# Cross-attention with two key sets: the order of the first query pack and the first heads' transfer on the SyncE queue

## The diff under test

The first high query pack waits only for the five high parts; the wait for the five low parts stands behind it, ahead of the low pack. The transfer of the first heads of the unit, which stood ahead of all packs, now stands behind the first part's two packs and ahead of the second part's. The same transfers with the same bytes are issued. The packs of the first unit, which the start-up issues, get the moved wait too.

```diff
--- before.py
+++ after.py
@@ -331,11 +331,12 @@
                 u = BATCHES * j + b
                 if a == 0:
                     sp.wait_ge(qhi_rdy, CHUNKS * (u + 1))
-                    sp.wait_ge(qlo_rdy, CHUNKS * (u + 1))
                 high, low = (words(q[a * HD:(a + 1) * HD]).rearrange("p c n -> p (c n)") for q in (q_hi, q_lo))
                 heads = slice(a * CHUNKS, (a + 1) * CHUNKS)
                 sp.dma_start(words(q_pack[0:LOROW, b, heads, :]).rearrange("p h n -> p (h n)"),
                              high[:, None, :].to_broadcast([HD, PAIRED, CHUNKS * TOK])).then_inc(packed[b], 16)
+                if a == 0:
+                    sp.wait_ge(qlo_rdy, CHUNKS * (u + 1))
                 sp.dma_start(words(q_pack[LOROW:MAXROW, b, heads, :]).rearrange("p h n -> p (h n)"), low).then_inc(packed[b], 16)
 
             def bring_max(j, b):
@@ -406,10 +407,12 @@
                     load_residual(*last_unit(j, b))
                 if more:
                     pack_last(nj, nb)
+                if more:
+                    pack(nj, nb, 0)
                 bring_heads(j, b, 0)
                 if more:
-                    for a in range(PARTS):
-                        pack(nj, nb, a)
+                    pack(nj, nb, 1)
+                    pack(nj, nb, 2)
                     bring_max(nj, nb)
                 if not more:
                     bring_early_sums()
```

## What the kernel has to compute

```python
enc, vip = ctx[:, :end_pos, :], ctx[:, end_pos:, :]        # 120 and 8 tokens
q  = heads(x @ Wq.T)
k, v   = heads(enc @ Wk.T), heads(enc @ Wv.T)
kv, vv = heads(vip @ Wk_vip.T), heads(vip @ Wv_vip.T)
out     = softmax(q @ k.T / 6) @ v
vip_out = softmax(q @ kv.T / 6) @ vv
y = out @ Wo.T + vip_out @ Wo_vip.T + x
```

## Where the time went without the edit

| what | value |
|---|---|
| time, median of 3 runs | 503.53 us (503.03 to 504.81) |
| profiled execution: its own time / its span | 499.96 us / 498.2 us |
| granted TensorE clock, mean | 0.99 |
| PE busy | 473.5 us (95%), 3460 matmuls |
| DVE / ACT / POOL busy | 347.9 (70%) / 290.6 (58%) / 286.8 (58%) us |
| DMA | 83.65 MB, mean 168 GB/s |
| chain that ended last | PE 70%, DMA 10%, DVE 6%, SPq 4%, ACT 4% |
| in it, q_pack<-rows (the maxima) | DMA 2% |

### Profiler output for the unedited kernel

One profiled execution on the slowest core, in us unless ns is written; L12 is line 12 of the kernel. 1 busy time (PEld: TensorE's weight loads), 2 busy tenths in 40 slices (PEclk: granted clock), 3 DMA queues, 4 the chain that ended last, 5 costly groups with the idle time before them and its releaser, 6 DMA issues.

```text
span 498.2 us, 10967 instructions
## 1 busy us (share of the span) xinstructions
PE 473.5 (95%) x3460; PEld 444.3 (89%) x3460; DVE 347.9 (70%) x746; ACT 290.6 (58%) x586; POOL 286.8 (58%) x249
## 2 busy tenths in 40 slices
PE   6999989999999999999999999999999999997787
PEld 5485676999999999999999999999999999997687
DVE  0445357877878686969595968778686859696773
ACT  1322377838576575848494838476665748474730
POOL 2282394756658493838474757667483938472521
PEclk9989999999999999999999999999999999999799
DMA  8996275566566656565665656665666666645324
GB/s 243 357 302 176 78 207 149 142 157 182 153 184 165 165 168 164 161 159 173 163 180 140 193 150 181 161 185 152 166 179 160 164 148 171 167 123 146 109 51 142
DMA packets 34826, 83.65 MB, mean 168 GB/s; under 512 B 4874, under 2 KB 20974, under 8 KB 34038
## 3 DMA queue, kind: packets, MB, share of 16 engines
q1 hardware_dynamic: 34806, 83.40, 60.7%
HBM read 30.68 MB, written 9.44 MB: 81 GB/s over the span
## 4 chain that ended last, share of the span: by engine, by line
PE 70%; DMA 10%; DVE 6%; SPq 4%; ACT 4%; issue 3%; POOL 2%; DVEq 0%; ACTq 0%; POOLq 0%
PE q_bank L521 22%; PE o_bank L671 20%; PE v_bank L581 10%; PE q_bank L540 6%; PE s_bank L569 5%; DMA raw_q<-in_wq_rest 3%; DMA q_pack<-rows 2%; PE o_bank L605 2%; DVE o_raw L1196 2%; DMA o_all<-o_raw 2%; DMA rows<-o_raw 1%; SPq L362 1%; PE v_bank L796 1%; PE s_bank L810 1%; PE o_bank L810 1%
## 5 line engine op out<-in xcount | busy, mean ns | idle before, releaser
L891 POOL TENSOR_TENSOR p_lo<-p_raw,p_hi 128x512 fp32r<-128x512 f32 x128 | 164.3, 1294 | 142.8 <-ACT p_hi L1017 140.5
L521 PE MATMUL q_bank<-x_hi,wq_hi 128*117 128x256 f32 (+1 forms) x400 | 114.2, 288 | 0.8 <-DVE wq_lo L1386 0.5
L1026 ACT COPY o_raw<-v_bank 46x512 f32<-46x512 f32 x128 | 72.8, 580 | 64.6 <-PE v_bank L581 62.0
L521 PE MATMUL q_bank<-x_hi,wq_lo 128*117 128x256 f32 (+1 forms) x400 | 109.5, 282 | 0.0
L1196 DVE TENSOR_TENSOR o_raw<-v_bank,o_raw 36x512 f32<-36x512 f32 x128 | 88.6, 693 | 17.5 <-ACT o_raw L1026 14.0
L1183 DVE TENSOR_REDUCE neg_max<-q_bank 128x3 f32<-128x360 f32 (+1 forms) x160 | 88.5, 553 | 12.4 <-PE q_bank L540 8.2
L671 PE MATMUL o_bank<-wo_hi,ot_hi 128*128 128x288 f32 x300 | 90.4, 301 | 0.6 <-DVE ot_hi L1263 0.6
L521 PE MATMUL q_bank<-x_lo,wq_hi 128*117 128x256 f32 (+1 forms) x320 | 90.4, 282 | 0.0
L671 PE MATMUL o_bank<-wo_lo,ot_hi 128*128 128x288 f32 x300 | 86.6, 294 | 0.0
L1016 ACT ACTIVATE p_raw<-s_bank 128x512 f32<-128x512 f32 x128 | 76.5, 598 | 12.2 <-PE s_bank L569 8.0
L581 PE MATMUL v_bank<-p_hi,v_st 128*100 128x256 f32 x256 | 69.2, 292 | 8.0 <-POOL p_lo L891 4.7
(11 more groups left out here) (154 smaller groups left out, 873.5 us busy)
## 6 DMA issues: line engine op xcount, KB each, us to landing
q_pack<-q_hi SPq DMA_DIRECT2D x48, 360.0 KB
x_raw<-in_xt SPq DMA_DIRECT2D x16, 640.0 KB, 6.8
resid<-in_x SPq DMA_DIRECT2D x16, 576.0 KB, 4.7
q_pack<-q_lo SPq DMA_DIRECT2D x48, 180.0 KB
out<-resid SPq DMA_DIRECT2D x15, 576.0 KB, 5.4
o_all<-o_raw SPq DMA_DIRECT2D x64, 128.0 KB, 2.6
o_all<-o_raw SPq DMA_DIRECT2D x48, 64.0 KB
raw_a<-in_wk SPq DMA_DIRECT2D x4, 288.0 KB, 5.2
```

The costliest lines, as they stand in the source:

```text
L521: mm = pe.matmul(bank[0:m, 0:TOK], w[0:k, kk, at:at + m], x[0:k, kk, :], start=(n == 0), stop=(n == len(terms) - 1))
L891: nc.gpsimd.tensor_tensor(p_lo[:, k % RING], p_raw[:, k % RING], p_hi[:, k % RING], ALU.subtract).then_inc(plo_rdy, 1)
L1026: nc.scalar.copy(o_raw[:, 2 * k:2 * k + 2, :], v_bank[k % 2][0:KEPT]).then_inc(kept, 1)
```

## Timing with the edit

Slower: a run takes 3.5% more time than it did.

The change made the kernel slower: 521.64 us against 503.17 us for the kernel before in the same comparison, a ratio of 1.0351 (95% interval 1.0322 to 1.038). That is 18 us; the forecast was no change that matters, 502.9 us.

What follows compares the result with a forecast made beforehand. TensorE was taken as the limit in the middle of the run, its waits bounding the gain at about 1.9 us; a third of that, about 0.6 us, off 503.5 us gave 502.9 us, range 501.4 to 504.6.

Steps and rivals of the forecast that it cites:

- no change that matters: Whole kernel: likeliest outcome, 502.9 us, range 501.4 to 504.6, chance 0.65, against 0.22 faster and 0.13 slower.
- the price of the moved issue: SyncE's queue: the first heads' issue, still 0.59 us, then stands ahead of the second pack.
- two gaps of 0.18 us: SyncE's queue around the first heads' issue: only these can be saved, at most 0.36 us a unit.
- The strongest way to the other side: Next unit's first scores: heads between the packs hold the maxima back 0.3 us in 15 units, 508 us; slower, chance 0.13.
- The bound on the gain: TensorE's waits for the maxima (1.2 us) and a low query pack (0.7 us) limit the gain to about 1.9 us.
- the heads themselves are not wanted early: First heads' transfer: they land later, but are wanted only when all sixteen heads are there; no size given.

## Looking back

### Why the prediction was wrong

The main cause: in its new place the transfer of a unit's first finished heads (128 KB) stands in SyncE's list directly behind the first two large transfers that pack the queries of the next unit. Its issue held SyncE for 2.65 us instead of 0.59 us, fewer bytes had moved by the time the row maxima were ready (143 GB/s in the 8.1 us until then, against 157 in the kernel before), and these maxima, which the first scores of the next unit need, landed on average 6.96 us after they were ready instead of 5.74 us. TensorE, which could have started those scores, waited. Moving that transfer alone, with the wait for the low parts left where it was, made the kernel slower by a ratio of 1.0549; moving the wait alone did nothing (1.0013). With the whole change in place but this transfer issued by ScalarE, the kernel took 495.5 us instead of 521.6 us, and with it one place later in SyncE's list 507.8 us.

The times below are means over every second unit from the third to the fifteenth; the landing is counted from the end of VectorE's low part of the maxima. First scores that wait for nothing start 5.80 us after it.

| place of the first heads' transfer | ratio to before | maxima land after | first scores wait | time of a unit |
|---|---|---|---|---|
| ahead of all packs (before) | 1 | 5.74 us | 0.2 us | 26.55 us |
| ahead of all packs, wait moved | 1.0013 | 5.81 us | 0.3 us | 26.67 us |
| between first and second part (the change) | 1.0351 | 6.96 us | 1.2 us | 27.70 us |
| the same, wait not moved | 1.0549 | 7.46 us | 1.8 us | 28.27 us |
| one place later, behind the second high pack | 1.0089 | 6.09 us | 0.3 us | 26.76 us |
| behind all packs, ahead of the maxima | 1.0142 | 6.60 us | 0.9 us | 26.99 us |
| behind the maxima | 1.006 | 4.94 us | 0 | 26.73 us |
| issued by ScalarE | 0.9826 | 5.24 us | 0 | 26.09 us |

(The wait is counted as how much later than 5.80 us after the maxima are ready the first scores start. The columns of waits and of unit times are over all units from the third or second on.) The change adds 1.0 us of waiting to a unit that grew by 1.15 us: over 14 units, 14 of the 18 us.

Step by step:

- **The step that failed: the price of the moved issue.** The prediction carried the heads' 0.59 us and the packs' issue times to the new order as they stood in the old one, found two gaps of 0.18 us to save, and let the maxima come at most 0.36 us a unit earlier. Those durations belonged to the place, not to the transfer. Ahead of the packs the 0.59 us lay in a gap in which SyncE had to wait for the query parts anyway: in one unit in the middle of the span the issue and the last low part both ended at 257.41. Two places on, the same transfer took 2.65 us; and the 2.93 us that the second high pack had shown before were the same hold, paid by whichever transfer came third.
- **The maxima were issued on time and landed late.** In one unit in the middle of the span their issue began 0.08 us after they were ready in the kernel before, and 0.15 us after the change (277.99 against 277.84). SyncE had come to the end of the packs 8.08 us after the last low part before and 8.19 us after the change, so its list ran hardly late. The prediction looked at that start only. Their own issue grew from 1.51 to 2.41 us, and they landed 6.95 us after they were ready instead of 5.63 us.
- **The strongest way to the other side was the right mechanism, mis-sized.** The prediction named heads that hold the maxima back by 0.3 us in each of 15 units, 508 us. The maxima came 1.2 us later, of which some 0.2 us was slack, so 1.0 us reached TensorE. The chance of 0.13 for slower was far too low for a transfer that TensorE was already seen waiting for.
- **The bound on the gain was wrong too.** The prediction read 1.9 us of waits at the first scores as all that a better list could give. With the heads issued by ScalarE a unit takes 26.09 us instead of 26.55, 6.4 us over 14 units, and the kernel 8.7 us less by the medians (6.3 us by the two profiled executions, which have the same mean clock, 0.99). TensorE's busy share hid this, as the stretch of one unit of the kernel before shows beside one of the kernel with the heads on ScalarE (columns: us, busy time of PE, PEld, DVE, ACT and POOL with the instructions, granted clock, DMA share, GB/s; PEld is TensorE's weight load):

```profile
271.17:298.05 26.88, 26.82 (x210) 26.16 (x208) 20.22 (x44) 17.10 (x35) 16.68 (x14) 1.00 0.61 165
```

```profile
268.45:294.54 26.09, 26.09 (x209) 25.94 (x208) 20.32 (x44) 17.34 (x35) 16.68 (x14) 1.00 0.62 169
```

TensorE counts as busy for 26.82 of 26.88 us, and yet the same work takes 26.09 us when nothing holds it. The records of its matmuls overlap (0.28 us long, 0.12 us apart), so a short gap between them need not show.

- **What held.** The moved wait costs nothing. That the heads themselves are not wanted early fits the list of TensorE's waits, in which the output projection waits 0.6 us in all for what is made of them, before and after; no run isolated it. TensorE's clock has no part in the loop: the granted clock is 1.00 in the unit stretches of the kernels before and after.

What the hold is. The list of SyncE's waits puts it down to VectorE: "SPq L363 <- DVE o_raw L1199", 47.2 us in all after the change. That is not the releaser. In the unit in the middle of the span, the second add, which the transfer waits for, ended at 268.00 + 0.69 = 268.69, and GpSimd's low parts of the last unit's heads, the other work it waits for, at 266.27 + 2.55 = 268.82, both ahead of the 271.05 at which the issue began. Packs that wait for no add at all are held just as long: 2.91 us with the heads one place later, 2.95 us with the wait alone moved. The Trainium skill, Perfetto Trace Analysis, DMA Instruction — HWDGE, says that the profiled window of such an instruction opens once all its semaphores are satisfied and ends when the sequencer is free again, so that it holds the wait for the descriptor generator and the generation of descriptors, and not the movement of data. By that, the 2.65 us are no semaphore wait, and the trace agrees, with the add done 2.4 us earlier. That the transfers ahead fill a queue, which then holds the next issue, fits this, but was not shown.

Why the place between the parts is the worst. While the small transfer was held, the DMA engines worked off the first packs, and when it came free, so goes the reading, they had its 128 KB in hand and not the next 360 KB, which took a further 1.15 us to issue. From 3 to 6 us after the last low part they moved 95 GB/s, against 133 with the heads one place later and 140 before. Exchanging the two neighbours took the maxima's landing from 6.96 to 6.09 us and the kernel from 521.6 to 507.8 us. The 114 KB left over, (133 - 95) x 3, are an estimated 0.53 us at the 217 GB/s of the next 3 us, and 0.85 us at the 134 GB/s that moved after the change from the moment the maxima were ready to their landing: more than half, or nearly all, of the 0.87 us. The whole stretch agrees: in the 8.1 us from the last low part to the moment the maxima were ready, in one unit of each kernel, 143 GB/s moved after the change, 157 before and 158 with the heads one place later, while SyncE came to the end of the packs 8.19, 8.08 and 8.10 us after the last low part. So the maxima are late in the main because bytes are left over ahead of them, and not because SyncE reached them late. The maxima's own longer issue (2.41 us against 1.73 us with the heads one place later) fits a queue that is fuller, but its share was not isolated. What fills the queue, its bytes, its transfers or its descriptors, is open.

The Trainium skill, DMA: Bandwidth & Descriptors, Issuing engines are not separate DMA queues, says that issuing from several engines at once saves only the sequencer's time, which it calls usually small beside the transfer. Here it counted: the move to ScalarE took the changed kernel from 521.6 us to 495.5 us with the same bytes, and a unit to 26.09 us from the 26.55 us of the kernel before, in which SyncE issues them about as early. Whether the sequencer's time or the other queue gave this, no run here separates.

### What to carry to other kernels

Price a transfer that is moved in a queue by what stands ahead of it in the new place, not by the issue time that it showed in the old one: an issue that is long in the trace may be a hold that the next transfer in that place will inherit. In a list that one engine works through in order, look for the last entry that a busy engine waits for, and keep small transfers that nobody needs soon out of the stretch ahead of it: into a gap of the list, or onto another engine's queue. Putting them behind that entry is only half an answer if the list's end is wanted too.

### What the runs showed of the hardware that was not expected

- One and the same transfer of 128 KB took 0.59 us to issue ahead of the packs, 2.65 us behind two of them, 0.97 us behind three, and 2.38 us behind all six on SyncE, and 0.55 us from ScalarE.
- In every order the issue that came third, behind the first two packs, was held for 2.6 to 3.0 us in every unit from the third on, whether it carried 128 KB or 360 KB.
- A unit in which TensorE counted as busy for 26.82 of 26.88 us still held 0.8 us that could be saved (0.46 us in the mean of 14 units).
